# Interleaving the statistics of the first slice with the set-up of the convolution matrices

### Which function is being tuned?

```python
x = x + s4(layernorm(x), Lambda, p, q, Vc, Ct, Bp, D, log_step)  # x: 2 x 8192 x 4096
# s4: y = irfft(rfft(u, n=2L) * rfft(K, n=2L))[..., :L] + D*u, L = 4096,
#     K is generated from the small inputs (64 states)
x = x + ffn(layernorm(x), A, B, Wr)
# ffn: scores = x @ Wr.T; gates = softmax(top 16 of 64); h = einsum('nd,krd->nkr', x, A)
#      out = 2 * einsum('nkr,kdr->nd', h * gates, B)             # rank 16
```

### What was edited?

The first slice is loaded in four quarters instead of one transfer. Its eight statistics steps (four blocks each) are no longer emitted ahead of stage 0: they are kept in a list, and after every twelfth operation of stage 0 one of them is emitted. What is left of the list, and the normalisation chain, is emitted after the last of the matrices. VectorE, ScalarE and TensorE no longer wait for the router weights (`ldg`) at the start; TensorE waits for them where it first uses them. In stage 2, two of the next slice's four gating chains are emitted one position later, behind the last adapter group's multiply.

```diff
@@ -234,10 +234,10 @@
         P.op(eng, fn, inc="sx")
 
     def uld_full(s):
-        return 16 if s == 0 else 16 + 64 * s
+        return 64 * (s + 1)
 
     def uld_q(s, b):
-        return 16 if s == 0 else 16 + 64 * (s - 1) + 16 * (b // 8 + 1)
+        return 64 * s + 16 * (b // 8 + 1)
 
     def emit_prep1(s):
         buf = UB[s % 2]
@@ -317,11 +317,17 @@
         P.wait("gpsimd", "sqg")
         P.dma("gpsimd", fn, "sqg")
 
+    PRE0 = []
+    SO_CTR = [0]
+
     def so(eng, fn):
         P.wait(eng, "seq")
         P.wait(eng, "sqd")
         P.wait(eng, "sqg")
         P.op(eng, fn, inc="seq")
+        SO_CTR[0] += 1
+        if SO_CTR[0] % 12 == 0 and PRE0:
+            PRE0.pop(0)()
 
     bload(lambda e: e.dma_start(out=identf.ap(), in_=identf_in.ap()))
     bload(lambda e: e.dma_start(out=identb.ap(), in_=identb_in.ap()))
@@ -364,17 +370,19 @@
                                            in_=wrt_in.ap()[128 * db:128 * (db + 1), :]))
 
     ONES64 = vs("o64")
-    for eng in ("vector", "scalar", "tensor", "sync", "gpsimd"):
+    for eng in ("vector", "scalar", "tensor"):
+        P.wait(eng, "ld0", P.count("ld0"))
+    for eng in ("sync", "gpsimd"):
         P.wait(eng, "ld0", P.count("ld0"))
         P.wait(eng, "ldg", P.count("ldg"))
-
-    P.dma("sync", lambda e: e.dma_start(out=UB[0].ap()[:, :], in_=u_in.ap()[0]), "uld")
+    LDG_ALL = P.count("ldg")
+
+    for q in range(4):
+        P.dma("sync", lambda e, q=q: e.dma_start(
+            out=UB[0].ap()[:, q * 4096:(q + 1) * 4096],
+            in_=bass.AP(u_in, q * 4096, [[16384, 128], [1, 4096]])), "uld")
     _steps0, _b1, _b2 = emit_prep1(0)
-    for _st in _steps0:
-        _st()
-    emit_chain1(0, _b1, _b2)
-
-    P.wait("tensor", "sx", rb_cnt[0])
+    PRE0.extend(_steps0)
 
     so("vector", lambda e: e.memset(ONES64, 1.0))
     ONE1 = onesrf.ap()[0:1, 0:1]
@@ -563,6 +571,10 @@
         w, k = w * 2, k + 1
     so("vector", lambda e: e.tensor_copy(cm_O1T.ap()[:, :], Vch.ap()[:, 0:512]))
     so("vector", lambda e: e.tensor_copy(cm_MtT.ap()[:, :], Tch[9].ap()[:, :]))
+
+    while PRE0:
+        PRE0.pop(0)()
+    emit_chain1(0, _b1, _b2)
 
     ONEC = state.ap()[:, 1020:1021]
     so("vector", lambda e: e.memset(ONEC, 1.0))
@@ -900,6 +912,7 @@
                 ghx.ap()[64:128, sl * 512 + 128 * t:sl * 512 + 128 * (t + 1)],
                 psA.ap()[:, 1792 + 128 * q:1920 + 128 * q][0:64, :]))
 
+    P.wait("tensor", "ldg", LDG_ALL)
     P.wait("tensor", "sx")
     for db in range(NBLK):
         P.op("tensor", lambda e, db=db: e.matmul(
@@ -1006,9 +1019,9 @@
                 elif kr == 6:
                     emit_gating_chain(s + 1, 0)
                     emit_gating_chain(s + 1, 1)
+                elif kr == 7:
                     emit_gating_chain(s + 1, 2)
                     emit_gating_chain(s + 1, 3)
-                elif kr == 7:
                     emit_gating_post(s + 1)
                     gq_done[s + 1] = P.count("gq")
         htl_after.append(P.count("v_ht"))
```

### Where does the old version spend its time?

The page is one execution under the profiler, slowest core; times in us unless marked ns, Lnnn a source line. Parts: engine busy times, 40 slices in busy tenths (PEclk is TensorE's granted clock), DMA queues, the critical chain, the costliest instruction groups (busy, mean ns, idle before and its releaser), DMA issues.

```text
span 1510.2 us, 13264 instructions; the slowest of 8 cores (1497.6 to 1510.2 us)
## 1 busy us (share of the span) xinstructions
PE 995.7 (66%) x3837; PEld 398.2 (26%) x3837; DVE 453.9 (30%) x954; ACT 194.9 (13%) x402; POOL 178.7 (12%) x221
## 2 busy tenths in 40 slices
PE   0425524677577578725368768768877918998995
PEld 0113313122122122212123323323332403443442
DVE  0032211635446437701522132221222003333332
ACT  0410002243332342100000010010001000000000
POOL 4620000062241352200000000000000000000000
PEclk9965555788898888856778888878888958999998
DMA  8200000883863624998200020020006084877775
GB/s 163 84 1 0 0 7 20 284 275 120 261 217 118 210 84 149 203 197 204 111 1 0 0 112 1 0 112 0 1 0 112 0 199 149 292 254 252 272 258 217
DMA packets 25088, 186.59 MB, mean 124 GB/s; under 512 B 7544, under 2 KB 8313, under 8 KB 12474
## 3 DMA queue, kind: packets, MB, share of 16 engines
q1 hardware_dynamic: 8842, 84.52, 16.0%
q0 software_dynamic: 12720, 34.11, 13.0%
q10 hardware_dynamic: 3456, 67.11, 12.1%
HBM read 119.15 MB, written 83.89 MB: 134 GB/s over the span
## 4 chain that ended last, share of the span: by engine, by line
PE 38%; DMA 25%; DVE 12%; issue 10%; POOL 6%; another core or an unknown queue 5%; ACT 3%; DVEq 1%; ACTq 0%; POOLq 0%; SPq 0%
PE psA L965 15%; DMA XF<-xsp_f 10%; DMA xsp_b<-U 6%; PE psA L1053 4%; POOL sqs L272 4%; DMA Bt_hi<-bt_in 3%; PE ps L811 2%; DMA U<-u_in 2%; PE psX L858 2%; DVE sqs L805 2%; DVE cvt L715 2%; PE psA L699 1%; PE ps L277 1%; PE psS L676 1%
## 5 line engine op out<-in xcount | busy, mean ns | idle before, releaser
L965 PE MATMUL psA<-X,At_sb 128*128 128x512 bf16 x1024 | 254.9, 412 | 0.0
L1053 PE MATMUL psA<-htl_b,Bt_hi 128*128 128x512 bf16 x512 | 136.6, 389 | 40.4 <-DMA Bt_hi<-bt_in 40.4
L1060 DVE SCALAR_TENSOR_TENSOR XF<-psA,XF 128x512 f32<-128x512 f32 x128 | 88.1, 691 | 198.0 <-PE psA L1053 120.0
L1053 PE MATMUL psA<-htl_a,Bt_lo 128*128 128x512 bf16 x512 | 135.7, 389 | 15.1 <-DVE XF L1060 15.1
L965 PEld LDWEIGHTS psA<-X,At_sb 128*128 128x128 bf16 x1024 | 106.3, 105 | 141.0 <-issue 42.4
L272 POOL TENSOR_TENSOR sqs<-ubf 128x512 bf16<-128x512 bf16 x128 | 130.9, 1055 | 64.9 <-ACT ubf L259 34.2
L264 PE MATMUL ps<-ubf,sumw 128*128 128x512 bf16 x128 | 58.5, 457 | 92.4 <-ACT ubf L259 92.4
L699 PE MATMUL psA<-ln1w,cm_T 128*128 128x512 bf16 x320 | 95.9, 400 | 0.0
L720 DVE TENSOR_TENSOR U<-U,cvt 128x512 f32<-128x512 f32 x128 | 89.9, 702 | 13.4
L259 ACT CAST ubf<-U 128x512 bf16<-128x512 f32 x128 | 74.0, 616 | 136.4 <-PE ps L264 43.9
L715 DVE TENSOR_TENSOR cvt<-psA,Rb 128x512 f32<-128x512 f32 x128 | 87.6, 684 | 9.6 <-PE psA L705 9.5
(11 more groups left out here) (228 smaller groups left out, 697.7 us busy)
## 6 DMA issues: line engine op xcount, KB each, us to landing
xsp_f<-U ACTq DMA_DIRECT2D x16, 2048.0 KB, 11.3
XF<-xsp_f SPq DMA_DIRECT2D x32, 1024.0 KB, 5.5
y_out<-XF ACTq DMA_DIRECT2D x8, 4096.0 KB, 17.9
U<-u_in SPq DMA_DIRECT2D x12, 2048.0 KB, 10.4
xsp_b<-U POOLq DMA_DIRECT2D x16, 1024.0 KB, 12.8
X<-xsp_b SPq DMA_DIRECT2D x3, 4096.0 KB, 13.4
At_sb<-at_in POOLq DMA_DIRECT2D x32, 256.0 KB, 51.1
X<-xsp_b SPq DMA_DIRECT2D x2, 2048.0 KB, 11.3
```

The source lines that it names most:

```text
L965: P.op("tensor", lambda e, kr=kr, db=db, pb=pb, xb=xb: e.matmul(psA.ap()[:, pb * 512:(pb + 1) * 512], At_sb.ap()[:, db * 1024 + kr * 128:d ...
L1053: P.op("tensor", lambda e, d=d, kbo=kbo, kb=kb, pb=pb, s1=s1, bt=bt: e.matmul(psA.ap()[:, pb * 512:(pb + 1) * 512], bt.ap()[:, kbo * DM + ...
L1060: P.op("vector", lambda e, dd=dd, pb=pb, xf=xf: e.scalar_tensor_tensor(xf.ap()[:, dd * 512:(dd + 1) * 512], psA.ap()[:, pb * 512:(pb + 1) ...
```

### How fast was the old version?

| | before |
|---|---|
| median of 3 runs | 1510.09 us (1506.83 to 1516.81) |
| profiled execution, its time and its span | 1511.89 us, 1510.2 us |
| spans of the eight cores in it | 1497.6 to 1510.2 us |
| TensorE matmul busy | 995.7 us, 66% |
| VectorE busy | 453.9 us, 30% |
| ScalarE busy | 194.9 us, 13% |
| GpSimd busy | 178.7 us, 12% |

### What was predicted before the run?

The prediction took the stretch from 0 to 260 us, ahead of the first slice, to be serial, with the set-up a chain of dependent small steps. Its sum was 1510 - 61 + 14 + 8 + 2 = 1473 us, range 1460 to 1490.

### Did it help?

Faster: a run takes 2.8% less time than it did.

The changed kernel takes 1470.72 us (median of 10 runs) against 1511.09 us (median of 10 runs), a ratio of 0.9723 with a 95% interval of 0.9692 to 0.9753. In some executions of any kernel here the cores of one die run slower, at a lower clock; the ratios and their intervals leave these out, the medians of ten do not. Forecast were 1473 us. In the profiled execution the eight cores span 1460.7 to 1465.8 us, against 1497.6 to 1510.2 us before.

What follows compares the result with a forecast made beforehand.

Steps and rivals of the forecast that it cites:

- The first matmul at about 45, minus 61 us: Start of the kernel: the set-up's first TensorE matmul comes at about 45 us instead of 106, minus 61 us.
- The five other steps, plus 14 us: Inside the set-up: five statistics steps stand between its matmuls, charged 14 of their 20 x 1.08 us.
- The normalisation chain, plus 8 us: After the set-up: the chain, 84.6 to 93 us before, now stands there, again serial, plus 8 us.
- The gating split, plus 2 us: Gating: one 0.68 us multiply ahead of the third gating chain of each of three slices, plus 2 us.
- The rest shifts as it is: Everything after 260 us, the first cast of slice 0, should shift unchanged; no term in the sum.
- The rival, a lower clock later: Main matmul stretch of 443 us: clock granted 0.78, not 0.84, returns 27 us, about 1500 us; no separate chance given.

### Why was the prediction right?

**The main cause.** The building of the convolution matrices is a chain of small dependent steps that needs neither the first slice nor its statistics. Before, it stood in the engines' queues behind the whole 28 us load, 32 statistics blocks and the normalisation chain: its vector work came behind VectorE's part of that chain, and its first matmul behind this vector work, at 105.7 us (median of the cores). After, the vector work runs under the load and is done at 27 us, and the first matmul stands only behind twelve blocks, of which eight need no more than the first quarter of the load: it comes at 44.5 us, 61.2 earlier. 19 us of this go to work that now stands inside or behind the set-up, so the first slice's convolution starts 42.2 us earlier, and what follows is shifted. The time fell by 40.4 us, to 1470.72 us, where 1473 were forecast.

**The sum, term by term.** Forecast were -61 (the first matmul), +14 (five statistics steps inside the set-up), +8 (the chain behind it), +2 (the gating) and 0 for the rest, together -37. The medians over the cores show -61.2, +11.5, +7.5, +1.0 and +2.9, together -38.3. The terms are right one by one to 3 us; that the total is within 2.3 us of the measured time is in part luck, since the misses of the small terms cancel.

**Two halves, both needed.** With the quarter loads alone, in the old order, the kernel took 1491.94 us; with the new order alone and one load, 1491.62 us; before it was 1511.09 and with both 1470.72. At the first cast of the slice the two are worth 20.8 and 23.0 us by themselves and 42.2 together. They nearly add up (43.8): the one shortens the wait for the data of the statistics, the other takes the later statistics steps and the normalisation chain out of the way of the set-up.

**The first matmul at about 45, minus 61 us: right.** The step was that three of eight statistics steps stand in TensorE's queue ahead of that matmul and that the third needs the second quarter, landing near 40. Measured were 44.5 us and a landing at 38.9 (median; 35.7 to 39.9 by core). That the queue order is the reason was shown by letting the steps begin only after the set-up's first four matmuls: they ran at 27.0 us, straight behind their operand, and the kernel took 1464.51 us. The Trainium skill, "TensorE: Matmul & The Clock Gate", section "The mechanism", says that matmuls start and end strictly in program order. The changed kernel's trace agrees: at 43.80 us on core 1 the set-up's matmul followed a statistics matmul by 0.3 us, though VectorE had been done with its operand for 16 us.

**The five other steps, plus 14 us: right in the gross, 11.5 net.** Three of them lengthen the stretch from the first matmul to the first squaring (the set-up squares its matrices repeatedly) from 16.2 to 25.2 us, 3.0 us each, and the other two cost 3.0 us each between squarings: 15 us together. The prediction missed that they also give something back. TensorE's granted clock was 0.50 (1.2 GHz) in the set-up before and 0.66 from 44 to 84 us after, a mean of stretches at 1.2 and at 2.4 GHz, with the dense statistics matmuls going before each rise; on each core three or seven of the squarings behind them took about 1.00 instead of 1.31 us, 1.2 to 2.4 us together. The set-up's four small reads from memory took 11.0 instead of 12.3 us in the median; this is not the steps' doing, for with the quarter loads alone, in the old order, they took 10.8. So between the first squaring and the last matrix only 2.5 us were lost instead of 6.

**The normalisation chain, plus 8 us: right.** It takes 8.4 us on one core after (193.0 to 201.4), and from the last matrix to the first cast the cores lost 7.5 us in the median. It is no saving of the change and no loss: it was serial ahead of the set-up and is serial behind it.

**The gating split, plus 2 us: mis-sized.** The sum charged a whole multiply of 0.68 us to each of three slices; the measured delay of the transposes is 0.34 us each, 1.0 in all. The direction was right: splitting the four chains between two positions gained nothing.

**The rest shifts as it is: nearly.** From the first cast to the end the cores took 1243.4 us before and 1247.3 after, in one profiled execution each, and within one execution the cores differ there by 7 to 9 us. One us of it is the gating. The other three are open: with quarter loads alone, which leave the gating as it was, it was 1249.7 us, so the gating is not their source, and one execution of before may also have been short there.

**The rival, a lower clock later: not there.** It needed the main matmul stretch to fall from a granted 0.84 to 0.78. It was granted 0.84 again, with 344.65 us busy against 345.64.

**The wait for the router weights: rightly without a term of its own, but closer than it looks.** With the wait put back for the three engines VectorE started 9.0 us later, the first matmul of the set-up came only 0.5 us later and the first cast 1.8. VectorE's early start is slack as long as TensorE's queue holds the matmul; yet on three of the eight cores VectorE's work now ended last, since part of it was slowed beside GpSimd. The kernel took 1475.97 us, 5 us more, of which some 3 are not placed.

### What carries over to other kernels?

Look at the first tenth of the timeline for a serial chain that needs no large data but stands behind a load in some engine's queue: what it gains by being moved is read as the time of its first operation on the engine that holds it, minus the time at which the work left ahead of it ends (105.7 and 44.5 us here). Work interleaved into such a chain isn't free, since the queue runs in order: count each piece at its measured delay (3.0 us for a step of four blocks here, against 4.3 us standing alone at 1.08 a block), and let it begin only when its data are there, or the chain waits for the data as well: with the steps beginning only behind the set-up's first four matmuls the kernel took 1464.51 us, another 6.2 less.

### What did the runs show of the hardware that was not expected?

- VectorE slowed beside GpSimd. With the wait for the router weights put back, VectorE's first stretch fell into the time of GpSimd's squares. A 1x64 float32 product of two tensors took 0.30 us a piece (six in 1.79 us), and 1.00 us a piece (six in 6.00 us) from the moment at which GpSimd ran its squares, which kept their pace of 1.01 us: one VectorE product for each GpSimd instruction. Reductions and single-input 1x1 operations beside it kept 0.14 to 0.21 us; the one single-input 1x64 operation took 0.18 us on core 0 and 0.68 on cores 1 and 7. The Trainium skill, "SBUF — State Buffer", section "SBUF: two separate sides", says that a VectorE instruction with two SBUF inputs and a GpSimd instruction that reads SBUF share a port pair, which the one that starts first holds for its whole instruction. The traces agree for the products: 1.00 us is the pace of GpSimd's instructions; the lock itself no run here shows. In the changed kernel VectorE's first stretch ends before GpSimd starts (27.5 and 31.2 us on core 1).
- Four serialised quarters come in later than one transfer. The single load landed at 49.3 us (median of the cores); with quarter loads alone they landed at 29.9, 38.3, 46.4 and 54.4 us. The last byte is 5 us later in the median and 7 on the slowest core, and the statistics still end 19 us earlier.
